# The last five chunks of a chunked scan, formed in PSUM and added to tokens already in the output

### Which function is being tuned?

```python
xn = layernorm(x)
s = xn + (scan(conv(rms(xn) @ w_x), dt, B, C) + D * x_conv) * silu(z) @ w_out   # 4 heads of 64, state of 128
g = silu(expert[argmax(xn @ Wg + bg)](xn))                                      # 8 experts, 128 -> 512 -> 128
out = x + s * g
```

### What was edited?

The expert tiles now all lie in steps 0 to 10. For chunks 11 to 15 the part that comes from the state is added in PSUM to the part from inside the chunk: the keys are multiplied with the cumulated decay ahead of time (`late_k`, four heads, from a further broadcast from memory), so four products per chunk take the place of two, and the multiplication with `ecum` and the sum go away. In chunks 14 and 15 `D` times the convolved input is a product with a diagonal matrix too (`dd`). In chunks 12 to 15 the normalised tokens are added to the projected result by a product with the identity. ScalarE loads its Silu table at step 10. The input `x` is copied to `out` in memory during the expert tiles, and the four groups are added to it by transfers of GpSimd with `accum_op=ALU.add`, in place of VectorE's addition and SyncE's store. The first three groups are finished within steps 13 to 15.

```diff
--- before.py
+++ after.py
@@ -49,7 +49,7 @@
 
 CONV = [(0, 4), (4, 3), (7, 3), (10, 3), (13, 3)]
 CONV_OF = [c for c, (_, count) in enumerate(CONV) for _ in range(count)]
-TILES = [2, 2, 2, 2, 2, 2, 2, 2, 2, 1, 1, 1, 1, 1, 0, 0]
+TILES = [3] + [2] * 10 + [0] * 5
 FIRST_TILE = [sum(TILES[:n]) for n in range(NT)]
 X_AT = {0: (2, 0), 1: (2, 1), 3: (3, 0), 4: (3, 1), 6: (4, 0), 7: (4, 1)}
 R12 = 3 * NH
@@ -63,11 +63,20 @@
 
 OWN_BANK = 8
 
-AHEAD = [n + 2 for n in range(11)] + [14] + [None] * 4
-SECOND = {10: 13, 11: 15}
+AHEAD = [n + 2 for n in range(10)] + [13, 15] + [None] * 4
+SECOND = {9: 12, 10: 14}
 
 POOL_FROM = 10
-POOL_SUMS = (10, 11)
+
+
+LATE = 11
+LATE_TOKENS = (NT - LATE) * P
+KEYS_AT = {3: 11, 6: 12, 9: 13, 10: 14, 12: 15}
+
+BY_D = (14, 15)
+
+LAID = NT - GT
+
 
 def mamba_moe(nc, x, w_in, w_out, w1, w2, consts, out):
     with ExitStack() as ctx:
@@ -126,7 +135,10 @@
         pc = sb("pc", [P, 3, P], BF16)
         rest = sb("rest", [P, 2, P])
         minus = sb("minus", [R12, NH, P], BF16)
-        ecum = sb("ecum", [P, 2, T])
+        ecum = sb("ecum", [P, 2, LATE * P])
+
+        late_k = sb("late_k", [P, NH, LATE_TOKENS])
+        dd = sb("dd", [P, 2, P])
 
 
         L = sb("L", [P, NT * NH, P])
@@ -186,6 +198,7 @@
         xn_stored, minus_in, pieces_in, pieces_r_in, ec_stored = (
             sem(n) for n in ("xn_stored", "minus_in", "pieces_in", "pieces_r_in", "ec_stored"))
         ecum_in = [sem(f"ecum_in{g}") for g in range(2)]
+        late_in, late_keys, dd_done = (sem(n) for n in ("late_in", "late_keys", "dd_done"))
         warm_zero, ident_ready, sums_ready, bf_ready, small_const, minus_ready = (
             sem(n) for n in ("warm_zero", "ident_ready", "sums_ready", "bf_ready", "small_const", "minus_ready"))
         bn_done, dve_pre, var_done, std_done, mean_done, stats_done, shift_done, rms_done = (
@@ -214,8 +227,7 @@
         y_ps, y1_done, y2_done, sum_done, yo_done, o_ps, s_done = (
             sem(n) for n in ("y_ps", "y1_done", "y2_done", "sum_done", "yo_done", "o_ps", "s_done"))
         f_in = [sem(f"f_in{g}") for g in range(NG)]
-        out_done = [sem(f"out_done{i}") for i in range(NG)]
-        gate_done, out_stored = sem("gate_done"), sem("out_stored")
+        gate_done, out_laid, out_stored = sem("gate_done"), sem("out_laid"), sem("out_stored")
         u_done = [sem(f"u_done{i}") for i in range(NG)]
 
         x_tiles = x[0].rearrange("(t p) d -> p t d", p=P)
@@ -238,7 +250,12 @@
             return list(range(FIRST_TILE[n], FIRST_TILE[n] + TILES[n]))
 
         def projected(n):
-            return bank[5][:, DI:DI + D] if n < OWN_BANK else bank[7][:, 0:D]
+            if n < OWN_BANK:
+                return bank[5][:, DI:DI + D]
+            return bank[7][:, 0:D] if n < LAID else bank[0][:, (n - LAID) * D:(n - LAID + 1) * D]
+
+        def late_bank(n):
+            return bank[1] if n % 2 else bank[6]
 
         f_tiles = f_rows[0:T, :].rearrange("(t p) d -> p t d", p=P)
 
@@ -285,22 +302,30 @@
             sp.wait_ge(ec_stored, 16)
 
             ec_heads = ec_rows.rearrange("(q b n) t -> b q (n t)", q=2, b=2)
-            for n, at in enumerate((slice(0, GP), slice(GP, T))):
+            for n, at in enumerate((slice(0, GP), slice(GP, LATE * P))):
                 for half in range(2):
                     sp.dma_start(ecum[half * HD:(half + 1) * HD, :, at],
                                  bc(ec_heads[half, :, at].unsqueeze(0), [HD, 2, at.stop - at.start])).then_inc(ecum_in[n], 16)
 
+            def late_rows():
+                sp.dma_start(late_k[:], bc(ec_rows.rearrange("(h n) t -> h (n t)", h=NH)[:, LATE * P:].unsqueeze(0),
+                                           [P, NH, LATE_TOKENS])).then_inc(late_in, 16)
+
             for j in range(4, NJ):
                 sp.wait_ge(f_ps, j - 3)
                 load_experts(j)
+                if j == 5:
+                    late_rows()
+                if j == 10:
+
+                    sp.dma_start(out[0].rearrange("(p t) d -> p (t d)", p=P), x[0].rearrange("(p t) d -> p (t d)", p=P))\
+                        .then_inc(out_laid, 16)
 
             for k in range(4):
                 sp.wait_ge(scattered[k], 16 * ((NJ - k + 3) // 4))
             for g in range(0, NG, 2):
                 sp.dma_start(f_all[:, group(g), :], f_tiles[:, group(g), :]).then_inc(f_in[g], 16)
-            for g in range(NG):
-                sp.wait_ge(out_done[g], 1)
-                sp.dma_start(out_tiles[:, group(g), :], xn[:, group(g), :]).then_inc(out_stored, 16)
+            sp.wait_ge(out_laid, 16)
             sp.wait_ge(out_stored, 16 * NG)
 
         @block.tensor
@@ -459,6 +484,9 @@
 
             def chunk_output(n):
 
+                if n >= LATE:
+                    late_output(n)
+                    return
                 if n == 0:
                     pe.wait_ge(m_done, 1)
                     pe.wait_ge(tap, 3 * 3)
@@ -473,6 +501,29 @@
                              L[:, n * NH + h, :], start=True, stop=True)
                 ins.then_inc(y_ps, 1)
 
+            def late_output(n):
+
+                b, at = late_bank(n), (n - LATE) * P
+                if n == LATE + 1:
+                    pe.wait_ge(y2_done, 2 * LATE)
+                elif n > LATE:
+                    pe.wait_ge(yo_done if n - 2 in BY_D else y2_done, n - 1 if n - 2 in BY_D else 2 * (n - 1))
+                for q in range(2):
+                    cols = b[:, q * P:(q + 1) * P]
+                    if n in BY_D:
+                        pe.wait_ge(dd_done, 2)
+                        mm(cols, dd[:, q, :], cv[:, q, n * P:(n + 1) * P], start=True, stop=False)
+                    for h in (2 * q, 2 * q + 1):
+                        mm(cols[h % 2 * HD:(h % 2 + 1) * HD, :], x_dt[:, n % 6, h * HD:(h + 1) * HD], L[:, n * NH + h, :],
+                           start=(n not in BY_D), stop=False)
+                    if q == 0:
+                        pe.wait_ge(state_done, n)
+                        pe.wait_ge(late_keys, n - LATE + 1)
+                    for h in (2 * q, 2 * q + 1):
+                        ins = mm(cols[h % 2 * HD:(h % 2 + 1) * HD, :], state[:, n % 2, h * HD:(h + 1) * HD],
+                                 late_k[:, h, at:at + P], start=False, stop=True)
+                ins.then_inc(y_ps, 1)
+
             def project_out(n):
                 if n == 0:
                     pe.wait_ge(load_wo, 16)
@@ -480,9 +531,12 @@
                     pe.wait_ge(state_done, n + 3)
                 else:
                     pe.wait_ge(yo_done, n + 1)
-                    pe.wait_ge(s_done, n)
+                    pe.wait_ge(s_done, min(n, LAID))
+                if n >= LAID:
+
+                    mm(projected(n), ident[:], xn[:, n, :], start=True, stop=False)
                 for h in range(2):
-                    ins = mm(projected(n), yo[:, n % 2, h, :], wo[:, h, :], start=(h == 0), stop=(h == 1))
+                    ins = mm(projected(n), yo[:, n % 2, h, :], wo[:, h, :], start=(h == 0 and n < LAID), stop=(h == 1))
                 ins.then_inc(o_ps, 1)
 
             def tile(j, between):
@@ -517,6 +571,8 @@
                     c, h = X_AT[n]
                     pe.wait_ge(tap, 3 * (2 * c + h))
                     conv_inputs(c, h, 7)
+                if len(js) > 2:
+                    tile(js[2], lambda: None)
 
             pe.wait_ge(bf_ready, 5)
             pe.wait_ge(minus_in, 16)
@@ -709,9 +765,14 @@
                     inputs(AHEAD[n])
                 if n in X_AT:
                     last_tap(*X_AT[n])
+                if len(js) > 2:
+                    tile(js[2])
 
             for n in range(NT):
                 step(n)
+                if n == LATE - 1:
+
+                    a(half_b[:], half_b[:], ACT.Silu)
             for k in range(4):
                 act.wait_ge(scattered[k], 16 * ((NJ - k + 3) // 4))
             for g in range(1, NG, 2):
@@ -801,15 +862,15 @@
             for j in range(4):
                 gather(j)
 
+            pool.wait_ge(ident_ready, 2)
+            pool.wait_ge(small_const, 4)
+            for q in range(2):
+                g.tensor_scalar(dd[:, q, :], ident[:], d_col[:, q:q + 1], None, ALU.mult).then_inc(dd_done, 1)
+
             def decayed_state(n):
                 pool.wait_ge(state_done, n)
                 g.tensor_tensor(state_d[:].rearrange("p (h d) -> p h d", h=NH), state[:, n % 2, :].rearrange("p (h d) -> p h d", h=NH),
                                 bc(sm[:, 10, n * NH:(n + 1) * NH].unsqueeze(2), [P, NH, HD]), ALU.mult).then_inc(dec_done, 1)
-
-            def add_outputs(n):
-                pool.wait_ge(y1_done, n)
-                pool.wait_ge(y2_done, 2 * n + 2)
-                g.tensor_tensor(y1[:, n % 2, :, :], y1[:, n % 2, :, :], y2[:, n % 2, :, :], ALU.add).then_inc(sum_done, 1)
 
             for n in range(NT):
                 if POOL_FROM <= n and n + 1 < NT - 1:
@@ -818,8 +879,11 @@
                     if j + 4 < NJ:
```

(60 more changed lines are left out.)

### Where does the old version spend its time?

One profiled execution on the slowest core, in us unless ns is written; L12 is line 12 of the kernel. 1 busy time (PEld: TensorE's weight loads), 2 busy tenths in 40 slices (PEclk: granted clock), 3 DMA queues, 4 the chain that ended last, 5 costly groups with the idle time before them and its releaser, 6 DMA issues.

```text
span 146.1 us, 2937 instructions
## 1 busy us (share of the span) xinstructions
PE 130.0 (89%) x922; PEld 98.8 (68%) x922; DVE 108.9 (75%) x322; ACT 80.1 (55%) x195; POOL 72.7 (50%) x98
## 2 busy tenths in 40 slices
PE   6979997989998999999999999999999998998200
PEld 2438743433235988889898899989899997996100
DVE  0888499997048959878579696788786968897792
ACT  3078593595899975546372836464555556201530
POOL 7977996404602064827474737455555464161000
PEclk9999999999999999999999999999999999999855
DMA  3904000857789856656574828574656600001944
GB/s 114 365 7 52 0 0 30 281 173 250 238 156 235 187 181 199 181 185 180 186 212 152 256 103 281 162 266 128 222 136 202 215 20 17 6 18 37 268 144 144
DMA packets 16455, 22.59 MB, mean 155 GB/s; under 512 B 2216, under 2 KB 8920, under 8 KB 16440
## 3 DMA queue, kind: packets, MB, share of 16 engines
q1 hardware_dynamic: 12488, 17.25, 40.2%
q0 software_dynamic: 1840, 4.12, 9.7%
q10 hardware_dynamic: 2112, 1.05, 2.6%
HBM read 18.47 MB, written 3.64 MB: 151 GB/s over the span
## 4 chain that ended last, share of the span: by engine, by line
PE 62%; DVE 17%; DMA 9%; ACT 4%; issue 4%; SPq 1%; POOL 0%; POOLq 0%; DVEq 0%
PE pair_a L418 13%; PE bank L427 13%; PE bank L472 5%; PE bank L334 4%; PE bank L468 3%; PE pair_b L458 3%; DMA xs<-x 3%; PE pair_b L485 3%; DMA hT<-pc 2%; DMA L<-f_rows 2%; PE bank L439 2%; DVE xn L1159 2%; PE pair_b L447 2%; PE pair_b L404 2%; PE bank L328 2%
## 5 line engine op out<-in xcount | busy, mean ns | idle before, releaser
L796 POOL DMA_INDIRECT f_rows<-f_t,tok_out x23 | 23.6, 1024 | 34.9 <-ACT f_t L658 34.6
L791 POOL DMA_INDIRECT xg<-xn_rows,tok_in x23 | 22.4, 972 | 19.4 <-DVE tok_out L1059 7.0
L427 PE MATMUL bank<-w_t,hT 128*128 128x128 f32 x184 | 25.7, 283 | 0.0
L418 PEld LDWEIGHTS pair_a<-xgT,w_t 128*128 128x128 f32 x184 | 22.8, 191 | 4.1 <-issue 2.6
L418 PE MATMUL pair_a<-xgT,w_t 128*128 128x128 f32 x184 | 24.8, 278 | 0.7 <-ACT xgT L647 0.7
L427 PEld LDWEIGHTS bank<-w_t,hT 128*128 128x128 f32 x184 | 22.3, 191 | 2.4 <-issue 2.4
L1044 DVE SCALAR_TENSOR_TENSOR cv<-bank,half_w,cv 128x384 f32<-128x384 f32 (+3 forms) x30 | 19.3, 643 | 4.6 <-ACT cv L608 3.8
L651 ACT ACTIVATE hT<-pair_a 128x512 f32<-128x512 f32 x23 | 13.7, 596 | 10.7 <-PE pair_a L418 10.6
L647 ACT ACTIVATE xgT<-pair_a 128x128 f32<-128x128 f32 x23 | 6.3, 278 | 22.0 <-PE pair_a L412 22.0
L641 ACT ACTIVATE x_w<-x_dt,sm 128x64 f32<-128x64 f32 x60 | 15.8, 342 | 0.5 <-DVE x_dt L1066 0.5
L1073 DVE TENSOR_TENSOR L<-L,pair_b 128x512 f32<-128x512 f32 x15 | 10.3, 685 | 5.0 <-PE pair_b L447 5.0
(11 more groups left out here) (185 smaller groups left out, 249.7 us busy)
## 6 DMA issues: line engine op xcount, KB each, us to landing
w_t<-w SPq DMA_DIRECT2D x46, 256.0 KB, 3.4
ecum<-ec_rows SPq DMA_DIRECT2D x2, 768.0 KB, 13.1
xn_rows<-xn POOLq DMA_DIRECT2D x1, 1024.0 KB, 6.3
out<-xn SPq DMA_DIRECT2D x4, 256.0 KB, 2.2
xs<-x SPq DMA_DIRECT2D x2, 256.0 KB, 3.8
xs<-x ACTq DMA_DIRECT2D x2, 256.0 KB, 4.2
ecum<-ec_rows SPq DMA_DIRECT2D x2, 256.0 KB, 8.1
L<-f_rows SPq DMA_DIRECT2D x2, 256.0 KB, 4.1
```

The lines of the kernel that those rows point to most:

```text
L418: ins = mm(bank[j % 2][:, h * P:(h + 1) * P], w1_t[:, j % 4, h * P:(h + 1) * P], xgT[:, j % 3, :], start=True, stop=True)
L427: ins = mm(bank[3][:, 0:D], hT[:, j % 2, h, :], w2_t[:, j % 4, h * D:(h + 1) * D], start=(h == 0), stop=(h == HC - 1))
L791: g.indirect_dma_start(xg[:, j % 4, :], None, xn_rows, bass.IndirectOffsetOnAxis(tok_in[:, j:j + 1], 0))\
L796: g.indirect_dma_start(f_rows, bass.IndirectOffsetOnAxis(tok_out[:, j:j + 1], 0), f_t[:, j % 4, :], None)\
```

### How long did it take before?

| what | value |
|---|---|
| median of 3 runs | 148.65 us |
| the profiled execution | 147.8 us |
| its span in the trace | 146.1 us |
| TensorE matmul busy | 130.0 us (89%) |
| VectorE busy | 108.9 us (75%) |
| ScalarE busy | 80.1 us (55%) |
| GpSimd busy | 72.7 us (50%) |
| chain that ended last | TensorE 62%, VectorE 17%, DMA 9%, ScalarE 4%, issue 4% |

### Faster or slower?

Slower: a run takes 5.2% more time than it did.

The changed kernel takes 157.66 us in the median of four runs (155.60 to 159.34), the kernel before beside it 148.64 us. The ratio is 1.052, with a 95% interval of 1.040 to 1.064: slower by about 5%. The ratios in this document leave disturbed executions out (of the changed kernel those of 158.25 and 159.34 us, the profiled one among them), the medians do not, so the two can differ by a per cent for one kernel. The profiled execution of the changed kernel took 159.34 us, its span is 157.6 us.

A forecast was written before the change was run, and what follows sets the result against it. TensorE was taken to bound the kernel until the last expert tile, then the scan itself: 137 + 0.7 multiply + 4 store + 0.2 waits = 142 instead of 146.1; from 148.65 to 144.6 us, range 142.0 to 147.8.

The forecast's parts named there:

- The new ending of the scan: Last five chunks: 2.6 us more TensorE products against 1.5 to 3 us of late gaps that go away.
- the sum of the prediction: At the kernel's end: 137 + 0.7 + 4 + 0.2 of waits = 142 instead of 146.1, some 4 us less.
- sentence on the other side: Adding in memory several times slower than storing, broadcast and token copy holding up expert weights: 151 us; slower had chance 0.08.
- the storing transfer at the end: Behind the last multiply: GpSimd's adding transfer, estimated at 4 us with the addition and the slower issue.
- the path of the gates: Last expert tile about 6.5 us earlier, near 124; rows back near 131, so gates no longer set the end.
- TensorE's end: End of TensorE's products in the scan: near 137, where it ended before.
- 2.6 us of additional products: Last five chunks on TensorE: 0.8 us for state products plus 1.8 us for diagonal and identity products.
- 1.5 to 3 us of gaps: TensorE gaps between the late steps, some 1.5 to 3 us, that were to go away.

### Why was the prediction wrong?

The prediction was 144.6 us with a range of 142.0 to 147.8, and the kernel took 157.66 us, against 148.64 before. The new ending of the scan does what was forecast of it, but two things that the change adds cost more than it brings: one large load in the middle, and another way to store at the end.

**The main cause is one large broadcast issued among the expert weights.** It brings the decay rows of the last five chunks, 1280 KB to 128 partitions, and SyncE issues it just ahead of the weights of expert tile 6. Those weights took 11.7 us to arrive where 3.4 us was the median. TensorE, which sets the pace there, stood still, and was then granted only 1.2 GHz (clock 0.50 from 70 to 75 us), so that the eight products of tile 6 took 2.07 us, against 1.05 in the kernel with both repairs (the broadcast cut up, the store put back). Against that kernel it is 6.2 us of waiting and 2.0 us of slow products. Put alone into the kernel before, with nobody reading the rows, the broadcast made 148.06 into 154.35 us. With the broadcast cut into four pieces of 320 KB, two tiles apart, the changed kernel went from 157.66 to 152.94 us, and the long wait was gone. The step that failed was to count the bytes of the broadcast as off the path: the sum of the prediction had no term for them. "The larger broadcast and the copy of the tokens hold up the expert weights" stood only in its sentence on the other side, which named the mechanism and gave it 151 us together with a slow addition. The room could have been counted. Tile 6 was due 3.26 us after tile 5, that is at 65.43 us, and its last weights were issued at 59.89, once the tile whose buffer they take was done. That leaves 5.5 us. The usual 3.4 us fit into them, 11.7 us do not, and the difference is the 6.2 us that were lost.

The Trainium skill's page "DMA: Bandwidth & Descriptors", section "Queues, rings and completion order", says that on each DMA engine the descriptors of an issuing queue are consumed in the order of the ring. The trace is consistent with it: the rows issued at 56.61 us landed after 11.5 us, at 68.1, and the weights issued behind them at 59.89 landed at 71.63. It is not the whole account. With the store put back, a gather of tokens that GpSimd issued on another queue took 11.72 us beside the burst as well. And with 1280 KB read from 128 different rows, in the same place of the same queue, the weights behind took 7.2 us and the kernel 153.27 us. So the source of the burst counts beside its size: one set of rows read for all 128 partitions landed in 11.5 us, the different rows in 8.6 us.

**The second cause is the storing transfer at the end, which was priced at half of what it takes.** The prediction set 0.7 us of multiply, an estimate of 4 us for GpSimd's transfer and 0.2 us of waits. Behind the last multiply stood 8.1 us. With VectorE's addition and SyncE's store put back, and without the copy of the input, it was 3.3 us, and that repair alone took 157.66 to 153.70 us. What fills the 8.1 us: 0.3 us until GpSimd is free to issue, 5.1 us from issue to landing, and 2.7 us from the landing to the end of the span. From GpSimd without addition 256 KB land in 2.6 us, from SyncE in 2.2, and behind SyncE's landing only 0.4 us are left. Without the addition but still from GpSimd, 5.8 us stood behind the last multiply. So the trace puts 2.3 us on the addition in memory and 2.5 us on GpSimd's store in place of VectorE's addition and SyncE's store. The time was 155.65 us, and its ratio of 1.048 (1.043 to 1.053) is not clear of the 1.052 of the changed kernel, so the price of the addition is shown by the trace alone. What the saved addition of VectorE was worth on the path is one operation of 0.69 us. The prediction's other side had adding "several times slower than storing"; it was about twice as slow.

The same page of the Trainium skill, section "Anatomy of one DMA — SWDGE (gpsimd) path", gives a fit for GpSimd's transfers, 2.0 us plus the bytes over 436 GB/s. For 256 KB that is an estimate of 2.6 us, and the plain store from GpSimd measured 2.6 us.

**Repaired together, they give back more than one by one.** With both repairs the time is 145.96 us against 148.65, a ratio of 0.984 (0.978 to 0.990); each alone gave 1.032 and 1.030, from 1.052. In the medians each alone took off 4.7 and 4.0 us, the two together 11.7 us. The traces tell where the rest lies. Against the span with both repairs (144.3 us) the one with the broadcast cut up alone (152.0) is longer by 4.9 us behind the last multiply, by 1.3 us at a wait for weights that took 7.55 us, behind the copy of the input to the output, and by 1.6 us ahead of the first expert tile. The one with the store put back alone (152.7) is longer by 6.7 us at the burst and by 1.7 us ahead of the first expert tile. The 1.3 us come with the copy: the same four pieces without it brought no such wait. The 1.6 and 1.7 us lie where neither repair changes anything, and they stay open (below).

**Right: the path of the gates.** The prediction had the last expert tile end near 124 us, with the gates ready before the scan ends. In the changed kernel it ended at 132.6 us, later by the burst; with both repairs at 123.9 us. No multiply waited for a gate: in the changed kernel Silu of all four groups had ended at 141.9 us, and the first multiply began at 143.2 us.

**Mis-sized: TensorE's end.** The prediction put it near 137, where it had been. That is the start of the last product before (137.00); it ended at 137.8, so the sum was 0.8 us short by its own rows. With both repairs the last product ends at 140.0 us. Of these 2.2 us more, 0.8 lie ahead of the first expert tile. From there on TensorE is busy for 2.1 us more than before, where 2.6 us of additional products were priced, but it stands still for only 0.7 us less (2.0 against 2.7), where 1.5 to 3 us of gaps were to go away. The longest gap left is 1.2 us, up to 128.6 us, while VectorE works on the scores. VectorE is busy for 13.67 of the 15 us from 120 to 135 us there, and has three new products with the keys of 0.8 to 1.1 us among its work, one of them at 125.83 us, not long ahead of these scores; the sum had no term for them. Whether the gap closes without them was not tried. What the ending brings is behind the last product: 4.3 us in place of 8.3.

**Left open.** In the profiled execution of the changed kernel the granted clock was 0.88 from 10 to 20 us, against 1.00 before, and the first expert tile starts 1.35 us later (47.82 against 46.47). TensorE's warm-up products had taken 8.93 us instead of 7.36. The change touches nothing that TensorE does there. All six profiles of kernels with the new ending show such a stretch (0.78 to 0.91), the two with the old ending do not (1.00). No run isolated it, so it is not shown whether the new ending has a part in it. Nor does any run show what fills the 2.8 us after the last packet when GpSimd stores last.

### What carries over to other kernels?

A load that is off the critical path is not free when it shares the transfers with loads that are on it: compare the landing time of the others beside it with the microseconds between their issue and their use, and cut the load into pieces that these can take. A long stall of a busy TensorE is paid twice, once in waiting and once at the clock granted after it. Take the price of the last transfer from a row of the same kind, engine and operation, because it stands on the path alone.

### What did the runs show of the hardware?

- Reading one set of rows for 128 partitions was slower than reading 128 different rows of another tensor, with the same bytes and pieces: 1280 KB landed in 11.5 to 12.9 us (four profiles) against 8.6 us (one profile), and with the engines of the transfers full in both cases they moved 162 to 195 GB/s against 345 GB/s from 60 to 65 us.
- A transfer of 256 KB from GpSimd that adds to what is in memory landed in 4.8 to 5.3 us, one without addition in 2.6 to 2.7 us. Its issue took 1.3 to 1.5 us against 0.75 to 0.86.
- With GpSimd's transfers last, the span went on for 2.8 to 3.5 us after the last packet (four profiles), with SyncE's for 0.8 to 0.9 us (four profiles).
- After TensorE had stood still for 1.0 and then 4.8 us, its work went on at 1.2 GHz (granted clock 0.50 from 70 to 75 us); that cost 2.0 us more. The kernel before with the broadcast alone shows the same 0.50 in the same stretch, after waits of 0.9 and 3.6 us. With the store put back a wait of 4.8 us was followed by a mean of 0.66 over the five microseconds from 70 us, at a cost of 0.5 us. After waits of 1.1 us, in two profiles, the clock stayed at 1.00.
